# Last attention group: its epilogue and store placed in the graph stage, x1 octets loaded in the order 0, 2, 4, 6, 1, 3, 5, 7

**Profile.** The page is one execution under the profiler, slowest core; times in us unless marked ns, Lnnn a source line. Parts: engine busy times, 40 slices in busy tenths (PEclk is TensorE's granted clock), DMA queues, the critical chain, the costliest instruction groups (busy, mean ns, idle before and its releaser), DMA issues. The chain is left out here.

```text
span 2683.3 us, 114554 instructions
## 1 busy us (share of the span) xinstructions
PE 2577.1 (96%) x49987; PEld 2065.9 (77%) x49987; DVE 2071.5 (77%) x7417; ACT 1565.6 (58%) x1712; POOL 179.1 (7%) x301
## 2 busy tenths in 40 slices
PE   7599999999999999999999999599999999999999
PEld 7599999999999999999999999354444445444444
DVE  4888899899999999999999999665555555555554
ACT  6688889989999999999999998231000000000000
POOL 2121011011001110111011000000000000000000
PEclk9799999999999999999999999799999999999999
DMA  7898566676576566666576111200000000000000
GB/s 117 223 146 105 91 113 96 93 121 95 93 120 104 86 121 102 95 115 104 84 127 101 52 48 56 91 1 1 0 0 0 0 0 1 12 20 32 0 31 16
DMA packets 83985, 188.85 MB, mean 70 GB/s; under 512 B 9120, under 2 KB 26528, under 8 KB 83872
## 3 DMA queue, kind: packets, MB, share of 16 engines
q0 software_dynamic: 41472, 67.13, 26.5%
q1 hardware_dynamic: 42400, 120.41, 13.8%
HBM read 371.66 MB, written 17.17 MB: 145 GB/s over the span
## 5 line engine op out<-in xcount | busy, mean ns | idle before, releaser
L638 ACT ACTIVATE MK<-SN,TB 128x1024 fp8e5<-128x1024 f32 x1328 | 1388.5, 1139 | 8.9 <-PEq L183 8.9
L566 PE MATMUL acc<-XR,MK 128*128 128x66 f16 x32768 | 1040.9, 194 | 13.5 <-issue 8.4
L566 PEld LDWEIGHTS acc<-XR,MK 128*128 128x128 fp8e5 x32768 | 1028.8, 98 | 15.2 <-issue 15.0
L883 PE MATMUL sum<-ED,HS 128*128 128x512 fp8e5 x4096 | 890.3, 379 | 0.1
L1047 DVE TENSOR_SCALAR ED<-PK 128x128 uint16 (+1 forms) x4096 | 462.3, 187 | 413.5 <-PE sum L883 413.4
L883 PEld LDWEIGHTS sum<-ED,HS 128*128 128x128 f16 x4096 | 400.8, 98 | 478.4 <-issue 3.7
L705 DVE TENSOR_TENSOR MK<-MK,AU 128x2048 uint16<-128x2048 uint16 x512 | 623.8, 1218 | 75.5 <-ACT MK L638 72.0
L690 DVE TENSOR_SCALAR MK<-SN,NT 128x1024 fp8e5<-128x1024 f32 x720 | 519.8, 746 | 0.0
L566 PE MATMUL acc<-XR,AU 128*128 128x99 f16 x8192 | 404.0, 212 | 5.7 <-issue 1.9
L566 PEld LDWEIGHTS acc<-XR,AU 128*128 128x128 fp8e5 x8192 | 388.0, 99 | 11.1 <-issue 9.8
L1031 ACT ACTIVATE OT<-sum,SC 128x512 f32<-128x512 f32 x16 | 9.7, 690 | 360.8 <-PE sum L883 360.8
(11 more groups left out here) (127 smaller groups left out, 684.3 us busy)
## 6 DMA issues: line engine op xcount, KB each, us to landing
XR<-xs SPq DMA_DIRECT2D x128, 528.0 KB, 3.8
CA<-in_adj POOLq DMA_DIRECT2D x224, 256.0 KB, 10.3
SN<-srow SPq DMA_DIRECT2D x8, 2048.0 KB, 15.2
xs<-X SPq DMA_DIRECT2D x8, 1056.0 KB, 9.9
CB<-in_adj POOLq DMA_DIRECT2D x56, 128.0 KB, 7.9
PK<-in_x SPq DMA_DIRECT2D x8, 512.0 KB, 6.1
XG<-in_x SPq DMA_DIRECT2D x8, 512.0 KB, 6.2
x<-XG SPq DMA_DIRECT2D x8, 512.0 KB, 6.5
```

What stands on the lines that cost most here:

```text
L566: return pe.matmul(acc[:, bank, col:col + rhs.free_size()], lhs, rhs, start=False, stop=False, skip_group_check=True)
L638: c = act.activation(MK[:, n % MASKS, h, :], SN[:, g % 2, h, :], ACT.Relu, bias=TB[:, n, h:h + 1], scale=BIG, saturate=False)
L883: mm = pe.matmul(acc[m][:], HS[:, n, part, :], edges, start=(opens and n == 0 and part == 0), stop=(n == NB - 1 and part == 1), skip_group ...
```

**Timings so far.**

| what | value |
|---|---|
| time, 3 runs | median 2688.05 us (2680.72 to 2688.54) |
| the profiled execution | time 2685.09 us, span 2683.3 us |
| TensorE matmul busy | 2577.1 us, 96% of the span |
| VectorE / ScalarE busy | 2071.5 us, 77% / 1565.6 us, 58% |
| last full-rate attention matmuls end | about 1682.1 us |
| epilogue of group 7, operations 0-2, 3-5, 6-8, 9-11 | 4.1, 1.7, 1.9, 3.7 us |
| store of group 7 issued | 1695.14 us |
| granted TensorE clock, 1682.0 to 1698.0 / 1698.0 to 1706.0 / 1706.0 to 1717.6 / 1717.6 to 1900 us | 0.64 / 0.50 / 0.52 / 1.00 |
| moments of one octet (VectorE) | 2.2 us |

**Reference program.**

```python
def reference(x, adj, W, a, w_self_0, w_neigh_0, w_self_1, w_neigh_1):   # x 8192x128, adj 8192x8192 of 0 and 1
    h = jnp.maximum(_layernorm(x), 0.0)
    # graph attention, 4 heads of 32: h_k = h @ W[k], energy = leaky_relu(s_src[:, None] + s_dst[None, :], 0.2)
    # attention = softmax(where(adj > 0, energy, -9e15)), result = attention @ h_k
    x = x + _L0_gnn_ref(h, adj, W, a)                                    # this x is called x1 in the kernel
    h = jnp.maximum(_layernorm(x), 0.0)
    # two layers of h = relu(h @ w_self.T + (A @ h) @ w_neigh.T), A = adj as numbers
    return x + _L1_gnn_ref(h, adj, w_self_0, w_neigh_0, w_self_1, w_neigh_1)
```

**Patch.** Tiles that both stages use (H1T, EV, XG, AB, SM, MEAN, HMAX, ID2, WR) are made once outside the stages. SN, the scores of two groups, lies in H1T, one group's in columns of even octets and the other's in those of odd ones; some tiles of the input stage lie in EV and in the half of SN that is unused then, and OT and XL of the graph stage lie in EV and XG. The constants and weights are loaded in group 7's third chunk, octets 0, 2, 4 and 6 of x1 in its chunks 4 to 7. The attention block ends with the copies of the last sums. The graph stage takes octets in the order 0, 2, 4, 6, 1, 3, 5, 7 and runs the twelve epilogue operations of group 7 by threes behind the unpacking of its first four quads; its store and the loads of the odd octets follow.

```diff
 # attention_stage, sync
+                    if g == OCT - 1 and c == 2:
+                        sp.dma_start(mem["ID2"][:], ident).then_inc(consts_in, 16)
+                        for i, w in enumerate(weights):
+                            sp.dma_start(mem["WR"][:, i, :], w).then_inc(consts_in, 16)
+                    if g == OCT - 1 and 4 <= c < 8:
+                        if c == 4:
+                            sp.wait_ge(gt_act, g * NB)
+                            sp.wait_ge(gt_dve, g * NB)
+                            sp.wait_ge(x1_out, 16 * 4)
+                        u = 2 * (c - 4)
+                        sp.dma_start(mem["H1T"][:, 1024 * u:1024 * u + 1024].rearrange("p (b d) -> p b d", d=D), x1_q[u]) \
+                          .then_inc(x1_in[u], 16)
-            store_x1(OCT - 1)
-            sp.wait_ge(x1_out, 16 * OCT)
+            sp.wait_ge(x1_out, 16 * (OCT - 1))
+            sp.wait_ge(xg_in, 16 * OCT)
 # attention_stage, vector
             copy_acc(OCT - 1)
-            for i in range(EP):
-                epilogue(OCT - 1, i)
+            dve.wait_ge(ev_dve, OCT * 5 + 5)
 # graph_stage
+    OCTETS = (0, 2, 4, 6, 1, 3, 5, 7)
+    QUADS = [2 * u + i for u in OCTETS for i in range(2)]
 # graph_stage, sync
-            sp.dma_start(ID[:], ident).then_inc(consts_in, 16)
-            for i, w in enumerate((ws, wn, ws1, wn1)):
-                sp.dma_start(WR[:, i, :], w).then_inc(consts_in, 16)
-            for u in range(OCT):
+            sp.wait_ge(last_ep, EP)
+            sp.dma_start(group_rows(x1_dram)[OCT - 1], mem["XG"][:].rearrange("p h k x -> p h (k x)")).then_inc(last_out, 16)
+            sp.wait_ge(last_out, 16)
+            for u in OCTETS[4:]:
                 sp.dma_start(X1[:, PLANES * u:PLANES * u + PLANES, :], x1_q[u]).then_inc(x1_in[u], 16)
 # graph_stage, tensor
-                add_up(0, range(4 * q, 4 * q + 4), True)
-                if q == 7:
+                add_up(0, range(4 * QUADS[q], 4 * QUADS[q] + 4), True, 4 * q)
+                if q == 11:
 # graph_stage, vector
+            def last_rows(i):
+                if i > 0:
+                    dve.wait_ge(last_ep, i)
+                epilogue_op(dve, mem, OCT - 1, i).then_inc(last_ep, 1)
 ...
                 lo_parts(q, bank[2 + q % 2])
-                unpack_four(0, q)
+                unpack_four(0, q, QUADS)
+                if q < 4:
+                    for i in range(3):
+                        last_rows(3 * q + i)
                 if q % 2 == 1 and (q + 1) // 2 + 1 < OCT:
                     moments_of((q + 1) // 2 + 1)
```

More of the change, by code:

```diff
@@ L190, in input_stage @@
         FULL = space[:, NB * D:NB * D + 4 * PLANES * HEADS * HC].rearrange("p (s i q c) -> p s i q c", s=2, i=2, c=HC)
-        X = sb("X", [P, RING, 2, HEADS, 2 * HC], F16)
+        X = sb("X", [P, RING - PLANES, 2, HEADS, 2 * HC], F16)
         HT = sb("HT", [P, N], F32)
-        TS = sb("TS", [P, NB, 2 * HEADS], F32)
+        X3 = mem["EV"][:].rearrange("p k x -> p (k x)")[:, 0:PLANES * 4 * HC * 2].bitcast(F16) \
+            .rearrange("p (n i h x) -> p n i h x", i=2, h=HEADS, x=2 * HC)
+        spare = mem["SN"][:, 1]
+        HB = spare[:, 0, :].rearrange("p (i k d) -> p i k d", i=2, d=D)
+        TS = spare[:, 1, 0:512].rearrange("p (q j) -> p q j", j=2 * HEADS)
+        EB = spare[:, 1, 512:1024].rearrange("p (c q h) -> p c q h", c=2, h=HEADS)
+        Y = spare[:, 2, 0:512].rearrange("p (c q h) -> p c q h", c=2, h=HEADS)
+        YS = spare[:, 2, 512:768].rearrange("p (q h) -> p q h", h=HEADS)
+        DT = spare[:, 2, 768:1024].rearrange("p (q h) -> p q h", h=HEADS)
+        SG = spare[:, 3, 0:256].rearrange("p (q h) -> p q h", h=HEADS)
         MV = sb("MV", [P, NB, 2], F32)
@@ L197, in input_stage @@
         NM = sb("NM", [P, NB], F32)
-        HB = sb("HB", [P, 2, 4, D], F32)
-        SG = sb("SG", [P, NB, HEADS], F32)
         SR = sb("SR", [P, 2, P], F32)
@@ L236, in input_stage, with x_set @@
         x_q = x.rearrange("(u p b) d -> u p b d", u=OCT, b=PLANES)
+        def x_set(e):
+            return X[:, e % 4 * PLANES:e % 4 * PLANES + PLANES] if e % 4 < 3 else X3
         block = ctx.enter_context(nc.Block())
@@ L261, in _ @@
                 sp.dma_start(xs_dram[2 * e:2 * e + 2].rearrange("m p x -> p m x"),
-                             X[:, e % 4 * 8:e % 4 * 8 + 8].rearrange("p (m n) i h x -> p m (n i h x)", n=CHUNK)).then_inc(xs_out[e % 4], 16)
+                             x_set(e).rearrange("p (m n) i h x -> p m (n i h x)", n=CHUNK)).then_inc(xs_out[e % 4], 16)
                 if e == 3:
@@ L363, in _ @@
             act.wait_ge(below_max, 1)
-            act.activation(EB[:, 0], DT[:], ACT.Exp).then_inc(exps, 1)
-            act.activation(EB[:, 1], DT[:], ACT.Exp, scale=0.2).then_inc(exps, 1)
+            act.activation(EB[:, 0], DT, ACT.Exp).then_inc(exps, 1)
+            act.activation(EB[:, 1], DT, ACT.Exp, scale=0.2).then_inc(exps, 1)
             packing.keep_unit(act, 1)
@@ L371, in _ @@
                 for c in range(2):
-                    act.copy(X[:, e % 4 * 8:e % 4 * 8 + 8, 0, :, c * HC:(c + 1) * HC],
+                    act.copy(x_set(e)[:, :, 0, :, c * HC:(c + 1) * HC],
                              FULL[:, e % 2, c].rearrange("p (n h) c -> p n h c", h=HEADS)).then_inc(hi_done, 1)
@@ L428, in lo_parts @@
                     dve.wait_ge(hi_done, 2 * e + c + 1)
-                    places = X[:, e % 4 * 8:e % 4 * 8 + 8, :, :, c * HC:(c + 1) * HC]
+                    places = x_set(e)[:, :, :, :, c * HC:(c + 1) * HC]
                     dve.tensor_tensor(places[:, :, 1], FULL[:, e % 2, c].rearrange("p (n h) c -> p n h c", h=HEADS),
@@ L450, in _ @@
             dve.wait_ge(scored, 16)
-            dve.tensor_copy(TS[:], PS[:]).then_inc(ts_ready, 1)
+            dve.tensor_copy(TS, PS[:]).then_inc(ts_ready, 1)
             dve.wait_ge(ts_ready, 1)
@@ L454, in _ @@
             dve.tensor_reduce(MX[:, 0:4], tcol.rearrange("p q h -> p h q"), AX.X, ALU.max).then_inc(maxima, 1)
-            dve.tensor_copy(SG[:], scol).then_inc(s_gathered, 1)
+            dve.tensor_copy(SG, scol).then_inc(s_gathered, 1)
             dve.wait_ge(all_max, 1)
-            dve.tensor_tensor(DT[:], tcol, GM[:, 0:4].unsqueeze(1).broadcast_to([P, NB, HEADS]), ALU.subtract).then_inc(below_max, 1)
+            dve.tensor_tensor(DT, tcol, GM[:, 0:4].unsqueeze(1).broadcast_to([P, NB, HEADS]), ALU.subtract).then_inc(below_max, 1)
             dve.tensor_scalar(HMAX[:], GM[:, HEADS:HEADS + 1], TINY, None, ALU.max).then_inc(scales, 1)
@@ L460, in _ @@
             dve.reciprocal(RH[:], HMAX[:]).then_inc(scales, 1)
-            dve.tensor_tensor(YS[:], scol, GM[:, 0:4].unsqueeze(1).broadcast_to([P, NB, HEADS]), ALU.add).then_inc(scales, 1)
+            dve.tensor_tensor(YS, scol, GM[:, 0:4].unsqueeze(1).broadcast_to([P, NB, HEADS]), ALU.add).then_inc(scales, 1)
             dve.wait_ge(srows_ps, 1)
@@ L467, in _ @@
             dve.wait_ge(exps, 2)
-            dve.tensor_scalar(EB[:], EB[:], RH[:], XSCALE, ALU.mult, ALU.mult).then_inc(factors, 1)
+            dve.tensor_scalar(EB, EB, RH[:], XSCALE, ALU.mult, ALU.mult).then_inc(factors, 1)
             dve.wait_ge(factors, 1)
@@ L473, in _ @@
                 if e == 1:
-                    dve.tensor_scalar(Y[:, 0], YS[:], 0.8, 0.0, ALU.mult, ALU.min).then_inc(row_args, 1)
-                    dve.tensor_scalar(Y[:, 1], YS[:], -0.8, 0.0, ALU.mult, ALU.min).then_inc(row_args, 1)
+                    dve.tensor_scalar(Y[:, 0], YS, 0.8, 0.0, ALU.mult, ALU.min).then_inc(row_args, 1)
+                    dve.tensor_scalar(Y[:, 1], YS, -0.8, 0.0, ALU.mult, ALU.min).then_inc(row_args, 1)
                 if e >= 1:
@@ L479, in _, with group_rows, epilogue_op @@
             dve.tensor_copy(MEAN[:], PT[:, 1, 0:D])
-def attention_stage(nc, mem, packing, x, srow_dram, xs_dram, x1_dram):
-    TB, NT, AB, MEAN, HMAX, PK, SN, X, s_in, x_in = (
-        mem[n] for n in ("TB", "NT", "AB", "MEAN", "HMAX", "PK", "SN", "XR", "s_in", "xr_in"))
+def group_rows(v):
+    return v.rearrange("(h u p k) d -> u p h (k d)", h=HEADS, u=OCT, k=2)
+def epilogue_op(dve, mem, g, i):
+    EV, XG, AB, SM, MEAN, HMAX = (mem[n] for n in ("EV", "XG", "AB", "SM", "MEAN", "HMAX"))
+    edges = EV[:, :, 0:AW].rearrange("p k (h c) -> p k h c", c=HC)
+    heads = EV[:, :, AW:AW + HEADS * SLOTW].rearrange("p k (h x) -> p k h x", x=SLOTW)
+    split = EV[:, :, AW + XH * SLOTW:PLANEW].rearrange("p k (s part c) -> p k s part c", part=2, c=HC)
+    over, under = heads[:, :, :, 0:HC], heads[:, :, :, HC:2 * HC]
+    xg = XG[:].rearrange("p h k x -> p k h x")
+    wide = [P, PLANES, HEADS, HD]
+    if i == 0:
+        return dve.tensor_tensor(split[:, :, 0], split[:, :, :, 0], split[:, :, :, 1], ALU.add)
+    if i == 1:
+        return dve.tensor_tensor(under[:, :, 0:XH], edges, under[:, :, 0:XH], ALU.subtract)
+    if i == 2:
+        both = heads.rearrange("p k h (c x) -> p k (h c) x", c=2)
+        ab = AB[:, g * PLANES:g * PLANES + PLANES, :]
```

(142 more changed lines are left out.)

10 lines of the change are left out of this document (removed).

**Estimate beforehand.** TensorE was taken to bound both stages, leaving the hole between them: 19.6 us gained less 6 us given back is 13.6 us, from 2688.05 to about 2674.5 us, range 2667 to 2682.

**Effect.** The kernel now needs 0.61% less time.

| | before | after |
|---|---|---|
| time, median (4 runs each) | 2685.71 us (2680.72 to 2688.54) | 2668.56 us (2667.16 to 2670.42) |
| profiled execution: time / span | 2685.09 / 2683.3 us | 2670.42 / 2668.6 us |
| last copy of sums starts | 1682.93 us | 1683.28 us |
| graph stage starts | 1698.48 us | 1684.28 us |
| first sums of the graph stage | 1717.66 us | 1697.85 us |

The ratio after to before is 0.9939, 95% interval 0.9925 to 0.9953: of 2685.71 us, 16.4 us less (12.6 to 20.1). The forecast was 2674.5 us, 13.6 us less, range 2667 to 2682.

What follows compares the result with a forecast made beforehand.

Steps and rivals of the forecast that it cites:

- The hole: Between TensorE's large matmuls of both stages: group 7's epilogue and store, weights wait, first octet wait; removal brings sums 19.6 us sooner.
- The graph stage would start about 1 us after the end of the last copy: At the stage border: engines meet about 1 us after the last copy, so the graph stage starts near 1684.4.
- 13.5 us from VectorE's first operation to the first sums: Start of the graph stage: norming, turning and mixing remain, 13.5 us of 14.9 without the 1.35 us wait.
- 6 us given back: First four quads on VectorE: the epilogue's 11.6 us make the third and fifth quads each about 3 us late.
- epilogue operations 0 to 2 fit behind the first quad's unpacking with nothing to spare: VectorE, first quad: these operations, 4.1 us, fit behind the first unpacking with nothing to spare.
- operations 3 to 5: VectorE, ahead of the third octet's moments, whose chain through ScalarE ends in low parts: third quad about 3 us late.
- The odd octets of rows: Graph stage: odd octets have two quads' time for store and load and should be in time.
- The strongest way to the other side: First quads: late quads idle TensorE, clock stays at 0.50, four quads take 28 us more; kernel about 2702 us.
- The sum: Whole kernel: 19.6 us from the hole less 6 us given back is 13.6 us, 2688.05 to about 2674.5 us.

Runs made afterwards that it cites:

- the repeat: The changed kernel run again with no edit, beside the three other kernels on one chip: 2668.98 us, ratio 0.9940 to the kernel before.

**Why the prediction was right.**

What the change was worth. TensorE's large matmuls are the bound on both sides of the place where the attention stage ends and the graph stage begins; between them it did little for 34.7 us (from the last copy of sums at 1682.93 to the first sums of the graph stage at 1717.66). The change made that 14.6 us, 20.2 us less, because the last group's epilogue and its store no longer stand in front of the next stage (14.0 us with these moved alone) and its weights and first rows are already loaded when it starts (5.65 us with the loads moved alone). That is the main cause of the gain; 5.2 us of it are given back by two late quads, and the span came out 14.7 us shorter (2683.3 to 2668.6; the last copy came 0.35 us later). The parts were then measured one by one:

| kernel | last copy to first sums | third / fifth quad late | first sums to end | time, median |
|---|---|---|---|---|
| before | 34.73 us | none | 965.6 us | 2685.38 us |
| the change (first profile; time of the repeat) | 14.57 us | 2.7 / 2.5 us | 970.8 us | 2668.98 us |
| only the epilogue and store moved | 20.72 us | 2.5 / 2.5 us | 971.4 us | 2673.97 us |
| only the loads of weights and octets moved | 29.08 us | none | 966.8 us | 2678.07 us |
| the change, epilogue in VectorE's waits | 14.57 us | 1.1 / 0 us | 967.3 us | 2667.02 us |

Step by step:

- The hole (these 34.7 us) as a series of separate waits that all go away, 19.6 us: right. Moving the epilogue and store alone took 14.0 us out of it, moving the loads alone 5.65 us; together 19.7 us, against 20.2 us for both. They add to within half a microsecond, as waits in series do. All these kernels also have the tiles in their new places; if that alone had shortened the stretch, it would stand in both parts and make their sum larger than 20.2 us, which it isn't.
- The graph stage would start about 1 us after the end of the last copy: it starts 0.5 us after it (1683.77 to 1684.28).
- 13.5 us from VectorE's first operation to the first sums: 13.4 us measured.
- 6 us given back because epilogue operations stand on VectorE ahead of the preparation of the third and the fifth quad (a quad is four blocks whose rows are prepared together, then summed): 5.2 us measured, on those two quads, 2.7 and 2.5 us where 3 each were said.
- That epilogue operations 0 to 2 fit behind the first quad's unpacking with nothing to spare, and so cost nothing: this step failed. The second quad itself is on time (8.24 us after the first), but they delay the second quad's low parts and unpacking on VectorE, behind which the third octet's moments (the first step of norming the rows of the third quad) stand. When operations 3 to 7 were put where VectorE waits for ScalarE, and only 0 to 2 were left ahead of those moments, the third quad was still 1.1 us late. The whole of its delay was laid to operations 3 to 5, which are 1.7 us long and could not make it 3 us late by themselves: the estimate came near the measured 2.7 us, but not for the cause it names. Both quads are described alike by what stands ahead of one row, the deviations' reciprocal (VectorE's step after ScalarE has turned the moments into deviations): in the changed kernel it comes 5.95 us after the start of the second quad and 5.90 us after that of the fourth, against 2.24 us after either where the epilogue stays in the attention stage. Of these 3.7 us about 1 us was slack, the rest is lateness. In the run with 0 to 2 alone ahead of it the reciprocal came 4.32 us after: 2.1 us more than without, 1.1 us of lateness. No run moved operations 0 to 2 by themselves.
- The odd octets of rows, which need the last group's store, would be in time: right. No quad behind the fifth is late, though the store was issued only at 1728.72.
- The strongest way to the other side, the clock staying at 0.50 through late quads: it did not happen. The windows after (columns: stretch, its length in us, busy us of PE, PEld, DVE, ACT, POOL with instructions, granted clock, DMA share, GB/s) show 1.00 from the first sums on, in the two stretches with a late quad too:

```profile
1684.40:1690.80 6.40, 0.63 (x4) 0.42 (x4) 5.79 (x38) 3.25 (x7) 0.36 (x1) 0.60 0.01 3
1690.80:1695.00 4.20, 3.74 (x16) 3.24 (x16) 0.77 (x7) 3.73 (x10) 0.00 (x0) 0.50 0.00 0
1695.00:1697.80 2.80, 2.03 (x13) 1.68 (x12) 1.71 (x12) 2.80 (x8) 0.00 (x0) 0.85 0.00 0
1697.80:1706.00 8.20, 8.15 (x44) 4.45 (x45) 8.13 (x41) 0.76 (x2) 0.00 (x0) 1.00 0.00 1
1706.00:1717.00 11.00, 8.78 (x47) 4.50 (x46) 7.87 (x55) 4.82 (x13) 0.00 (x0) 1.00 0.00 0
1717.00:1736.00 19.00, 16.94 (x89) 8.97 (x90) 15.57 (x91) 5.27 (x14) 0.00 (x0) 1.00 0.24 81
```

The sum was 13.6 us; the profiled spans say 14.7, the times 16.4 (by the ratio) or 17.2 (by the medians). The forecast size lies inside the interval of the measured gain (12.6 to 20.1 us). What is left between the spans and the times is not explained by the change's parts; the moment at which the attention stage ends moves from run to run by more than that (see below). The four kernels timed beside the kernel before, three of them parts or variants of the change, were 0 to 2.8 us faster by the ratio than their parts add up to, each within its interval of about 3 to 4 us to either side; whether something more than scatter is in that stays open.

The "DMA: Bandwidth & Descriptors" page of the Trainium skill, section "Rules for kernel authors", advises to issue a transfer early, compute, and wait late, so that its fixed cost overlaps. The runs agree: the same loads cost 5.65 to 6.1 us at the start of the graph stage and nothing visible in the last attention group. In its section "Anatomy of one DMA" the page fits, for transfers issued from GpSimd, 2.0 us plus the bytes over 436 GB/s; as an estimate from it the store of 512 KB would take 3.2 us. The trace, with the store issued from SyncE, has it landed 2.9 us after its issue at 1695.14, and the first instruction of the next stage 3.34 us after it, at 1698.48.

**What to carry to other kernels.**

At a border between two stages, list what stands in series there (last epilogue, its store, the next stage's loads) and ask of each whether the next stage's first work needs it; here a change of order, so that the first half of the work needs none of it, took 20 us of idle time out of TensorE's way without removing any work. Work that is moved behind an engine's first steps should be placed by what stands behind it in the same queue, not by the engine's share of busy time: the same twelve operations cost 5 us ahead of a chain that goes through another engine, and 1 us when most of them stood inside the waits of that chain. Check small gains by distances inside the trace (event to event) when the times themselves scatter by more than the gain.

**What the runs showed of the hardware that was not expected.**

The end of the attention stage moves although nothing of its work differs: in two profiles of the same changed kernel the last copy started at 1683.28 and 1679.11 us. In all six profiles it started at 1679.05, 1679.11, 1681.94, 1682.93, 1683.28 and 1686.75 us, while the distance from it to the first sums repeated to 0.03 us between kernels with the same order there. Most of the scatter is there by the end of the first group, when the first copies on VectorE started between 322.2 us (only the epilogue moved) and 328.9 us (the epilogue in VectorE's waits). The granted clock goes along with it: over 110 to 330 us it was 0.99 in the two profiles with first copies at 322.2 and 322.8 us, and 0.96 or 0.97 in the four with 325.8 to 328.9 us. The windows of 110 to 330 us, first of the kernel before (first copies at 325.8 us), then of the run with only the epilogue moved:

```profile
110.00:330.00 220.00, 212.82 (x5986) 211.28 (x5984) 183.72 (x361) 191.24 (x194) 42.44 (x71) 0.96 0.82 114
```

```profile
110.00:330.00 220.00, 210.95 (x6089) 209.72 (x6090) 188.30 (x376) 195.95 (x199) 44.15 (x72) 0.99 0.82 114
```

The run with the clock at 0.99 has 103 more matmuls behind it in the same 220 us. Whether the clock is the cause, or follows from when the matmuls could be fed, was not tried.

Though the hole was 20 us shorter, the clock still fell in it: it was at 0.50 for most of the preparation before and after (after, 0.50 from 1690.8 to 1695.0 and 0.85 from 1695.0 to 1697.8), and back at 1.00 when the first sums began. The eight matmuls that mix the first quad took 1.92 us before and 1.91 us after, against 1.06 us at a clock of 1.00. What that adds to the 13.4 us of preparation was not tried.
